# Four fused graph layers on one core: the second layer's preparation spread over the program, and the LSTM's biases as one narrow product

## The chip, the cores and the metric

One core of a Trainium2 chip runs the whole program. The metric is the device time of one execution in microseconds (us), the median of several runs. The engines named below are those of the profile: PE multiplies matrices, DVE, ACT and POOL work on vectors, SP starts transfers. PE writes into eight banks of PSUM (bank_a0 to a3, bank_b0 to b3), from which DVE and ACT read.

## The reference, cut to what matters

The input x has 16 batches of 512 nodes with 128 features, adj is a 512 x 512 matrix. Four layers follow one another, each of the form x = x + layer(relu(layernorm(x))):

```python
# layer 0: eight Euler steps
f = alph * 0.5 * (adj @ h - h) + h @ w_eff - h + x0;  h = h + dt * f
# layer 1: attention on the edges
h = x @ W + b_lin;  scores = (h @ h.T) * adj, where(scores == 0, -1e16, scores);  softmax(scores) @ h + b
# layer 2: graph convolution
A_norm = adj + eye;  deg = A_norm.sum(0) + A_norm.sum(1) - diag(A_norm);  dinv = rsqrt(deg)
A_hat = A_norm * dinv[:, None] * dinv[None, :]
h = relu(batchnorm((A_hat @ x) @ W1.T + b1));  out = batchnorm(h @ W2.T + b2)
# layer 3: two convolutions, then four LSTMs over windows of 1 to 4 nodes
h = relu(adj @ (x @ Wg0 + bg0));  h = relu(adj @ (h @ Wg1 + bg1))
for p in 1..4:  h[last node of each window of p] = last state of LSTM_p over the window
```

In layer 3 the bias can be taken out of the product: adj @ (x @ Wg + bg) is (adj @ x) @ Wg plus the sum of each row of adj times bg.

## The kernel before, in words

All numbers are float32. A product is done in three passes on rounded halves: each operand is split into a rounded part (`hi`, written by ACT) and its rest (`lo`, written by DVE), and lines L42 to L44 multiply hi by hi, lo by hi and hi by lo. So each result that feeds another product goes PE, ACT (`hi`), DVE (`lo`), PE. Each engine takes its instructions in the order in which they are written; semaphores join the engines.

**Phase A** does layers 0 and 1 in nine turns over eight pairs of batches, one after the other on each engine. Turn 0 has only layer 0 of pair 0; turns 1 to 7 are one loop in which layer 0 of pair i (powers, Horner products, `x_t`, `R`) is mixed with layer 1 of pair i - 1 (project, `score`, softmax, transposes of the probabilities, `attend`), and the residual of pair i - 2; turn 8, the final one, has layer 1 of the last pair, and between its steps the preparation of layer 2. The loop's functions are named `turn` on each engine, and the steps in them by the same names on all.

In the final turn the preparation goes as follows. PE transposes the four columns of `adj` (`adj_transposes`, L596), ACT rounds them (`at_hi`, L777), DVE sums them (L994) and writes the rest (`at_lo`, L995). DVE then sums the rows and picks the diagonal (`degrees`, L999 to L1007), POOL raises the sum to the power -0.5, DVE makes four diagonal matrices from it (`diagonal`, L1013), PE turns them into one row that stands on all partitions (`dinv_by_column`, L582). PE transposes the columns of `adj` once more, DVE multiplies each by that row and adds dinv at the diagonal (`scaled`, L1033, L1035), ACT and DVE scale by dinv and split (`ah_t`, L1039). Eight filler products (`keep_warm`, L50) stand in PE's queue before the fourth column.

**Phase B** does layer 2: a block for the convolution with `A_hat` (which opens with 14 filler products), then a block for the second product, in whose later steps DVE prepares the weights and biases of layer 3 (`extra(j)`, j = 6 to 10).

**Phase C** does layer 3. Its head normalises layer 2's output on ACT (`norm_y`), transposes it on PE (`y_transposes`), adds it to X on DVE (`x2`), and runs the first convolution for two streams s0 and s1 of a pair each (`conv_input`, then `agg` on ACT and DVE, then `by_rows`). Four turns follow; each runs the second convolution (`conv_h1`, `by_features`), then ten LSTM steps for both streams in alternation, then `by_rows` of the next turn's pairs. A bias is added by `add_bias` (L1750, L1751), two products of 128 rows: the identity times the hi and the lo part of a bias of 128 x 512. The first convolution of the next turn is put between the LSTM steps, by the table `FILL = {(0, 2): 0, (0, 4): 1, (1, 4): 0, (1, 7): 1}` (stream and step: which of its two batches). The convolution's result stands in bank a1 or b1, which is also the bank of the gate FORGET, so the next step's FORGET has to wait in PE's queue until ACT and DVE have read it (`s.drained`, L1808).

## Time and profile before

| | |
|---|---|
| median of 3 runs | 1119.89 us (1119.88 to 1120.32) |
| the profiled execution's own time | 1120.0 us |
| its span | 1118.0 us |
| PE, DVE, ACT, POOL busy | 91%, 78%, 53%, 8% of the span |

The stages stand in the span like this (us from its start, read from the first instructions of each):

| stage | from | to |
|---|---|---|
| setup | 0 | 55 |
| turn 0 | 55 | 94 |
| loop turns 1 to 7 | 94 | 490.7 |
| final turn | 490.7 | 544.7 |
| phase B, two blocks | 544.7 | 657.75 |
| phase C, head | 657.75 | 700.5 |
| phase C, four turns | 700.5 | 1118.0 |

A busy share over the whole span says little here, since the stages have different limits: an engine's idle time counts only where the end of its stage hangs on it. In a row of the timeline the bracket at the end is the time that the engine was idle just before, with the instruction whose end released it.

### The profile page before, as it was taken

To read this page: it belongs to the slowest core of one execution; us is meant where nothing else is said; L and a number is where in the kernel's file an instruction comes from. 1 tells how busy PE (TensorE), PEld (TensorE's weight loads), DVE (VectorE), ACT (ScalarE), POOL (GpSimd) and SP (SyncE) were. 2 spreads that over 40 slices of the span, in tenths; PEclk is the share of its full clock that TensorE was granted. 3 is DMA by queue.
4 is the path that set the end of the run, shared out by engine and by line. 5 is a ranking of instruction groups with operands and counts; after the bars stand their busy time and mean duration, and the time that the engine had idled before them with its cause. 6 is when DMAs were issued, how large, how long until landed. Compare 5 with 4: busy or idle time off the path is not lost. (4 is left out here: it accounts for less than half of the span.)

```text
span 1118.0 us, 17466 instructions
## 1 busy us (share of the span) xinstructions
PE 1017.4 (91%) x5709; PEld 884.9 (79%) x5709; DVE 874.2 (78%) x2285; ACT 595.4 (53%) x1190; POOL 84.9 (8%) x98
## 2 busy tenths in 40 slices
PE   5898999999999999986899878989998998999886
PEld 4687888898888888874687557869976996898685
DVE  6846888888888887879897876578877877686877
ACT  2325353535353544444355853766576658663863
POOL 0002020202020201011000011000100010000000
PEclk9999999999999999998899989999999999999998
DMA  7000000000000000000200100000000010001001
GB/s 197 1 11 1 1 1 1 1 0 0 0 0 0 0 0 1 0 0 1 67 1 0 11 1 1 1 1 1 14 26 1 1 39 0 1 1 38 1 1 38
DMA packets 27560, 12.80 MB, mean 11 GB/s; under 512 B 7152, under 2 KB 26480, under 8 KB 27504
## 3 DMA queue, kind: packets, MB, share of 16 engines
q1 hardware_dynamic: 27504, 12.09, 4.3%
q8 instruction: 31, 0.51, 0.2%
q14 instruction: 25, 0.20, 0.1%
HBM read 7.89 MB, written 4.19 MB: 11 GB/s over the span
## 5 line engine op out<-in xcount | busy, mean ns | idle before, releaser
L767 ACT ACTIVATE Y<-Y,neg_max 128x512 f32<-128x512 f32 x64 | 46.0, 719 | 96.1 <-DVE neg_max L958 95.8
L1649 ACT ACTIVATE Y<-bank_a,gate_bias 128x512 f32<-128x512 f32 (+2 forms) x156 | 76.1, 566 | 30.3 <-PE bank_a L1786 30.0
L1649 ACT ACTIVATE Y<-bank_b,gate_bias 128x512 f32<-128x512 f32 (+2 forms) x156 | 75.9, 565 | 13.4 <-PE bank_b L1786 12.9
L1655 ACT ACTIVATE Y<-s_c 128x512 f32<-128x512 f32 (+2 forms) x88 | 45.5, 517 | 62.7 <-DVE s_c L1920 45.8
L169 POOL TENSOR_TENSOR ln_rstd<-ln_var,pow_half 128x8 f32<-128x8 f32 (+1 forms) x24 | 39.4, 1641 | 473.1 <-DVE ln_var L163 473.1
L42 PE MATMUL bank_a<-R_hi,x_t_hi 128*128 128x384 f32 x192 | 65.0, 339 | 0.0
L43 PE MATMUL bank_a<-R_lo,x_t_hi 128*128 128x384 f32 x192 | 65.0, 339 | 0.0
L44 PE MATMUL bank_a<-R_hi,x_t_lo 128*128 128x384 f32 x192 | 65.0, 338 | 0.0
L177 ACT ACTIVATE Y<-X,ln_shift,ln_rstd 128x128 f32 (+1 forms) x128 | 51.0, 484 | 15.4 <-POOL ln_shift L171 15.4
L596 PE MATMUL bank_b<-ident,Y 128*128 128x128 f32 x320 | 45.8, 279 | 9.7 <-ACT Y L767 7.1
L740 ACT ACTIVATE x_t_hi<-bank_a 128x512 fp32r<-128x512 f32 x48 | 26.8, 589 | 49.7 <-PE bank_a L596 31.5
L1940 DVE TENSOR_TENSOR Y<-Y 128x258 f32<-128x258 f32 (+3 forms) x88 | 48.3, 549 | 3.0
L1938 DVE TENSOR_TENSOR s_h_hi<-Y 128x512 fp32r<-128x512 f32 (+2 forms) x64 | 35.1, 548 | 19.8 <-ACT Y L1655 17.9
L596 PEld LDWEIGHTS bank_b<-ident,Y 128*128 128x128 f32 x320 | 38.2, 144 | 12.5 <-ACT Y L767 7.5
L755 ACT ACTIVATE probs_t_hi<-bank_b 128x512 fp32r<-128x512 f32 x48 | 27.0, 600 | 33.2 <-PE bank_b L596 33.2
L958 DVE CUSTOM_DVE_ANT_0 Y<-Y 128x512 f32<-128x512 f32 x64 | 42.5, 683 | 0.0
L154 DVE BATCH_NORM_STATS2 ln_stats<-X 128x6 f32 (+1 forms) x192 | 39.3, 277 | 1.2 <-DVE X L932 0.6
L1914 DVE TENSOR_TENSOR Y<-Y 128x258 f32<-128x258 f32 (+2 forms) x48 | 23.9, 498 | 18.1 <-ACT Y L1649 17.9
L42 PE MATMUL bank_a<-x_t_hi,at_hi 128*128 128x256 f32 x128 | 36.7, 287 | 0.9 <-DVE x_t_lo L918 0.9
L42 PE MATMUL bank_a<-x_hi,at_hi 128*128 128x256 f32 x128 | 36.0, 281 | 1.1 <-DVE x_lo L918 1.1
L42 PEld LDWEIGHTS bank_a<-R_hi,x_t_hi 128*128 128x128 f32 x192 | 36.0, 188 | 0.7
L43 PEld LDWEIGHTS bank_a<-R_lo,x_t_hi 128*128 128x128 f32 x192 | 36.0, 188 | 0.7
(434 smaller groups left out, 3465.2 us busy)
## 6 DMA issues: line engine op xcount, KB each, us to landing
X<-in_x_dram SPq DMA_DIRECT2D x16, 256.0 KB, 4.7
out_dram<-X SPq DMA_DIRECT2D x16, 256.0 KB, 2.5
adj_rows<-in_adj_dram SPq DMA_DIRECT2D x1, 1024.0 KB, 6.0
Y<-in_L_gnn_Whh_dram SPq DMA_DIRECT2D x1, 768.0 KB, 8.2
w_raw<-in_L_gnn_W_dram SPq DMA_DIRECT2D x2, 128.0 KB, 2.1
wg_raw<-in_L_gnn_Wg_dram SPq DMA_DIRECT2D x2, 64.0 KB, 1.9
bg_raw<-in_L_gnn_bg_dram SPq DMA_DIRECT2D x2, 64.0 KB, 2.8
w_raw<-in_L_gnn_w_dram SPq DMA_DIRECT2D x1, 64.0 KB, 5.5
```

The source lines that it names most:

```text
L42: pe.matmul(out, w.hi, x.hi, start=start, stop=False, skip_group_check=shared)
L43: pe.matmul(out, w.hi, x.lo, start=False, stop=False, skip_group_check=shared)
L44: return pe.matmul(out, w.lo, x.hi, start=False, stop=stop, skip_group_check=shared)
L154: last = dve.bn_stats(self.stats[:, t, :], self.tile(X, pair, k, b))
L169: pool.tensor_tensor(rstd, self.var[:, :], pow_half[:, :], ALU.pow).then_inc(self.has_rstd, 1)
L177: last = act.activation(self.rows[:, k, b, :], self.tile(X, pair, k, b), ACT.Identity, bias=self.of_tile(self.shift, n, t), scale=self.of_ ...
L596: last = pe.transpose(bank[:, k * P:(k + 1) * P], tile, ident[:, :])
L767: act.activation(probs[:, nt, :], scores[:, nt, :], ACT.Exp, bias=neg_max[:, b, nt:nt + 1], scale=-1.0, accum_out=row_sum[:, b, nt:nt + 1] ...
L958: dve.tensor_tensor_reduce(scores[:, nt, :], scores[:, nt, :], probs[:, nt, :], -1.0, 3.0e38, ALU.add, ALU.min, neg_max[:, b, nt:nt + 1]). ...
L1649: act.activation(dst, src, ACT.Tanh if g == CELL else ACT.Sigmoid, bias=gate_bias[:, p - 1, g:g + 1]).then_inc(s.gates_read, 1)
L1655: act.activation(dst, src, ACT.Tanh).then_inc(s.has_tc, 1)
L1940: dve.tensor_tensor(tc, tc, o, ALU.mult).then_inc(s.has_h, 1)
```

## The change

**The preparation of layer 2.** The sums of the columns and the degrees move into turn 0: PE transposes all four columns there (`column_transposes`), DVE sums them and the rows, POOL makes dinv. In the final turn the columns are transposed only once. `A_hat` is built on PE: each block of `adj` is multiplied by the diagonal matrix of dinv (`scaled_columns`), which scales its columns and transposes it at once, and the identity times that diagonal is added in the same bank; ACT and DVE then split it straight from the bank, with the scale dinv (`scaled_round`, `scaled_rest`). The steps stand between the last pair's steps, from the beginning of the turn on; the eight filler products of the final turn are gone. The last statistics of layer 2's norm come later on DVE, and the first pair's normalised rows (`normalise_dve`) are made in the final turn.

**The loop of phase A.** The first quarter of Horner's first step is put before the second `score`.

**The biases of layer 3.** `add_bias` becomes one product. Its operands have 12 rows (one tile of nodes after the other, for `by_rows`) or 3 rows (for `by_features`), in which the hi and lo parts of the sums and of the bias stand so that one pass gives the three products. DVE prepares them in the block of the second product in eleven steps, on 12 partitions, j = 6 to 13.

**Phase C.** The head is written in another order on PE, ACT and DVE, and its 24 filler products become 16. In the LSTM steps that are followed by a piece of convolution, `agg` comes earlier on ACT (before the copies of the even states, both of which now follow step 2 of s1) and on DVE (right after the state, before the next cell), and PE takes the gate FORGET last where it has to wait, and first at the second step of a window otherwise.

```diff
-                def adj_transposes(fills):
-                    for f in fills:
-                        if f >= A_BANKS:
-                            pe.wait_ge(l_drained, f - A_BANKS + 1)
-                        transpose_tiles(banks_0[f % A_BANKS],
-                                        [adj_rows[:, nt, (f % SCALED) * P:(f % SCALED + 1) * P] for nt in range(KT)]).then_inc(l_filled, 1)
+                def column_transposes():
+                    for k in range(KT):
+                        transpose_tiles(banks_1[k], [adj_rows[:, nt, k * P:(k + 1) * P] for nt in range(KT)]).then_inc(l_filled, 1)
...
-                def dinv_by_column():
+                def scaled_columns(k):
                     pe.wait_ge(has_diag_dinv, 1)
-                    pe.wait_ge(l_drained, DINV_FILL - A_BANKS + 1)
-                    for k in range(KT):
-                        last = pe.matmul(banks_0[DINV_FILL % A_BANKS][:, k * P:(k + 1) * P], ones_f, diag_dinv[:, k, :],
-                                         start=True, stop=True)
+                    bank = l_slot(SCALED + k)
+                    for nt in range(KT):
+                        out = bank[:, nt * P:(nt + 1) * P]
+                        last = pe.matmul(out, adj_rows[:, nt, k * P:(k + 1) * P], diag_dinv[:, nt, :], start=True, stop=nt != k)
+                        if nt == k:
+                            last = pe.matmul(out, ident[:, :], diag_dinv[:, nt, :], start=False, stop=True)
                     last.then_inc(l_filled, 1)
...
+                    if zero:
+                        horner(i, 0, (0,))
+                    if one:
                         score(j, 1)
                     if zero:
-                        horner(i, 0, range(KT))
...
+                        horner(i, 0, (1, 2, 3))
...
-                def scaled(ks):
-
+                def scaled_rest(ks):
                     for k in ks:
...
-                    if two:
+                    if two and zero:
                         dve.wait_ge(o_drained, PAIR * j + 1)
                         ln2.statistics(dve, X, j - 1, j - 1)
...
+                        ln2.normalise_dve(dve, X, 0, 0, rows)
                     if one:
                         attention(j, 1)
...
                 def add_bias(bank, n):
 
-                    pe.matmul(bank[:, :], ones_diag[:, :], bias.hi[:, n, :], start=True, stop=False, skip_group_check=True)
-                    pe.matmul(bank[:, :], ones_diag[:, :], bias.lo[:, n, :], start=False, stop=False, skip_group_check=True)
+                    part, whole = (sums_by_tile[:, :], bias_by_tile[:, :]) if n == 0 else (biases[0:3, 1, :], sums[0:3, :])
+                    pe.matmul(bank[:, :], part, whole, start=True, stop=False, skip_group_check=True)
...
-                    for g in gates_of(t):
+                    held = ahead and (s.number, n - 1) in FILL
+                    for g in sorted(gates_of(t), key=lambda g: g == FORGET and (1 if held else -1 if t == 1 else 0)):
...
                 y_transposes(range(0, Y_HEAD))
-                keep_warm(pe, bank_a[3], ident, 24)
+                keep_warm(pe, bank_a[3], ident, 16)
                 conv_input(s0, 0, 0)
-                y_transposes(range(5, 7))
-                conv_input(s1, 0, 0)
-                y_transposes(range(7, 9))
+                y_transposes(range(5, 8))
                 pe.wait_ge(s0.drained, 1)
                 conv_input(s0, 0, 1)
-                y_transposes(range(9, 11))
+                y_transposes(range(8, 10))
+                conv_input(s1, 0, 0)
+                by_rows(s0, 0)
                 pe.wait_ge(s1.drained, 1)
                 conv_input(s1, 0, 1)
-                y_transposes(range(11, 13))
-                by_rows(s0, 0)
-                y_transposes(range(13, 14))
+                y_transposes(range(10, 14))
                 by_rows(s1, 0)
```

Three places show what the change does to an engine's queue. The lines of the kernel after stand a few higher than those of before (L596 is L602, L42 is L43, L1628 is L1669, L1649 is L1690, L1655 is L1696, L1660 is L1701, L1857 is L1905).

The first place is PE's queue at the beginning of the final turn. Before, after the transposes of the first three columns of `adj`:

```order
L596 MATMUL bank_b<-ident,Y 128x128 x4
L596 MATMUL bank_a<-ident,Y 128x128 x4
L596 MATMUL bank_b<-ident,Y 128x128 x4
L50 MATMUL bank_b<-ident 128x128 x8
L596 MATMUL bank_a<-ident,adj_rows 128x128 x4
L42 MATMUL bank_b<-hn_t_hi,w_l_hi 128x512
```

And in the changed kernel:

```order
L602 MATMUL bank_b<-ident,Y 128x128 x4
L602 MATMUL bank_a<-ident,adj_rows 128x128 x4
L602 MATMUL bank_a<-ident,w_raw 128x128 x4
L587 MATMUL bank_a<-Y,adj_rows 128x128
L589 MATMUL bank_a<-Y,ident 128x128
L587 MATMUL bank_a<-Y,adj_rows 128x128 x3
L602 MATMUL bank_a<-ident,Y 128x128 x4
L602 MATMUL bank_b<-ident,Y 128x128 x4
L587 MATMUL bank_a<-Y,adj_rows 128x128 x2
L589 MATMUL bank_a<-Y,ident 128x128
L587 MATMUL bank_a<-Y,adj_rows 128x128 x2
L43 MATMUL bank_b<-hn_t_hi,w_l_hi 128x512
```

The fourth column, the weights and the first scaled column (L587, L589) have moved ahead of the two transposes of the last pair's input (`bank_a<-ident,Y`, `bank_b<-ident,Y`), the second scaled column ahead of the projection (`w_l_hi`).

The second place is ACT's queue in an LSTM turn, around step 2 of stream s0, the first that is followed by a piece of convolution. `s0_c` is the cell, whose tanh ACT takes; `s0_agg_hi` is the rounded result of the convolution; `by_class_hi` is the copy of the even states; the rows with gate_bias are the gates. Before:

```order
L1655 ACTIVATE Y2<-s0_c 128x512
L1660 ACTIVATE s0_by_class_hi<-s0_h_hi 128x86x6
L1628 ACTIVATE s0_agg_hi<-bank_a1 128x512
L1649 ACTIVATE Y2<-bank_b0,gate_bias 128x512
L1649 ACTIVATE Y2<-bank_b2,gate_bias 128x512
L1649 ACTIVATE Y2<-bank_b3,gate_bias 128x512
L1655 ACTIVATE Y2<-s1_c 128x512
L1660 ACTIVATE s1_by_class_hi<-s1_h_hi 128x86x6
L1649 ACTIVATE Y2<-bank_a0,gate_bias 128x512
```

And in the changed kernel:

```order
L1696 ACTIVATE Y2<-s0_c 128x512
L1669 ACTIVATE s0_agg_hi<-bank_a1 128x512
L1690 ACTIVATE Y2<-bank_b0,gate_bias 128x512
L1690 ACTIVATE Y2<-bank_b2,gate_bias 128x512
L1690 ACTIVATE Y2<-bank_b3,gate_bias 128x512
L1696 ACTIVATE Y2<-s1_c 128x512
L1701 ACTIVATE s0_by_class_hi<-s0_h_hi 128x86x6
L1701 ACTIVATE s1_by_class_hi<-s1_h_hi 128x86x6
L1690 ACTIVATE Y2<-bank_a0,gate_bias 128x512
```

The rounding of the convolution stands one copy earlier, and both copies stand together ahead of the gates of s0's step 3 (`bank_a0`).

The third place is PE's queue in the head of phase C, from the last product of s0's first batch on. Before:

```order
L44 MATMUL bank_a1<-at_hi,s0_f_lo 128x512
L1857 MATMUL bank_b0<-ident,Y2 128x128 x4
L1857 MATMUL bank_a0<-ident,Y2 128x128 x4
L42 MATMUL bank_b1<-at_hi,s1_f_hi 128x512
L43 MATMUL bank_b1<-at_lo,s1_f_hi 128x512
L44 MATMUL bank_b1<-at_hi,s1_f_lo 128x512
```

And in the changed kernel:

```order
L45 MATMUL bank_a1<-at_hi,s0_f_lo 128x512
L1905 MATMUL bank_b0<-ident,Y2 128x128 x4
L1905 MATMUL bank_a0<-ident,Y2 128x128 x4
L1905 MATMUL bank_b0<-ident,Y2 128x128 x4
L43 MATMUL bank_a1<-at_hi,s0_f_hi 128x512
L44 MATMUL bank_a1<-at_lo,s0_f_hi 128x512
L45 MATMUL bank_a1<-at_hi,s0_f_lo 128x512
```

Behind s0's first batch stood s1's first, into another bank (b1); now it is s0's second, into the bank (a1) from which ACT and DVE first have to read the first batch. s1's first comes after it.

## Rows read from the trace of the kernel before

**Rows 1.** Windows: us of the stretch, busy time (and count) of each engine, PEclk, DMA

```profile
94.00:490.70 396.70, 387.03 (x2335) 349.60 (x2334) 331.82 (x1031) 189.74 (x432) 52.76 (x52) 1.00 0.00 0
490.70:544.70 54.00, 32.48 (x175) 26.36 (x173) 45.86 (x130) 24.46 (x51) 7.19 (x7) 0.87 0.00 1
657.75:700.50 42.75, 35.80 (x215) 31.16 (x216) 29.77 (x111) 18.16 (x27) 7.64 (x12) 0.88 0.00 1
...
735.00:762.00 27.00, 22.04 (x96) 18.44 (x97) 19.41 (x35) 16.68 (x28) 0.00 (x0) 0.94 0.00 1
944.00:970.30 26.30, 21.29 (x92) 17.51 (x91) 17.53 (x26) 16.94 (x29) 0.00 (x0) 0.94 0.00 1
```

**Rows 2.** Waits of PE, whole span: total us, times, longest

```profile
PE bank_a L42 <- DVE s_agg_lo L1895: 15.0, 6, 3.5
PE bank_b L42 <- DVE probs_t_lo L941: 8.9, 8, 2.0
```

**Rows 3.** Timeline of PE, start of turn 0: start, duration, instruction, idle before

```profile
54.97 1.06 PE L596 MATMUL bank_a<-ident,Y 128*128 128x128 f32 x8 [2.72 <-DVEq L1129]
```

**Rows 4.** Timeline of PE and of DVE in a loop turn, around the second score

```profile
243.03 0.50 PE L42 MATMUL bank_b<-h_t_hi 128*128 128x512 f32 x1 [0.97 <-DVE probs_t_lo L941]
...
240.89 1.42 DVE L918 TENSOR_TENSOR x_lo<-Y,x_hi 128x256 fp32r<-128x256 f32 x4
```

**Rows 5.** Timelines of the final turn: ACT, DVE, then PE

```profile
502.21 0.60 ACT L777 ACTIVATE at_hi<-bank_a 128x512 fp32r<-128x512 f32 x1 [4.91 <-PE bank_a L596]
...
503.33 0.69 DVE L939 SCALAR_TENSOR_TENSOR hn_t_lo<-bank_a,hn_t_hi 128x512 fp32r<-128x512 f32 x1 [6.04 <-ACT hn_t_hi L755]
...
517.03 2.28 DVE L999 TENSOR_REDUCE rows_sum<-adj_rows 128x4 f32<-128x2048 f32 x1
...
520.65 1.25 DVE L941 TENSOR_TENSOR probs_t_lo<-bank_b,probs_t_hi 128x512 fp32r<-128x512 f32 x2
...
523.02 0.86 DVE L1013 TENSOR_SCALAR Y<-ident,dinv 128x128 f32<-128x128 f32 x4
...
529.98 0.42 DVE L1019 TENSOR_TENSOR m_lo<-bank_a,m_hi 128x256 fp32r<-128x256 f32 x1
...
535.89 0.67 DVE L941 TENSOR_TENSOR probs_t_lo<-bank_b,probs_t_hi 128x512 fp32r<-128x512 f32 x1
...
538.24 0.63 PE L42 MATMUL bank_b<-probs_t_hi,hn_t_hi 128*128 128x512 f32 x1
```

**Rows 6.** Timeline of PE, start of phase B

```profile
544.73 4.99 PE L50 MATMUL bank_b<-ident 128*128 128x128 f32 x28 [1.56 <-PEq L552]
```

**Rows 7.** Timelines of the head of phase C: PE, then ACT

```profile
673.54 0.50 PE L42 MATMUL bank_a<-at_hi,s_f_hi 128*128 128x512 f32 x1 [4.13 <-DVE s_f_lo L1888]
...
678.77 0.48 PE L42 MATMUL bank_b<-at_hi,s_f_hi 128*128 128x512 f32 x1
...
682.44 0.48 PE L42 MATMUL bank_a<-at_hi,s_f_hi 128*128 128x512 f32 x1
...
676.54 2.92 ACT L1697 ACTIVATE Y<-Y,bn 128x512 f32<-128x512 f32 x4
```

**Rows 8.** Timeline of PE, the two products of a bias

```profile
709.02 0.40 PE L1750 MATMUL bank_a<-bias_hi,ones_diag 128*128 128x512 f32 x1
709.25 0.40 PE L1751 MATMUL bank_a<-bias_lo,ones_diag 128*128 128x512 f32 x1
```

**Rows 9.** Timelines of the second LSTM turn: PE, then ACT, then DVE

```profile
843.71 0.51 PE L42 MATMUL bank_a<-s_h_hi,ah_t_hi 128*128 128x512 f32 x1 [3.48 <-DVE s_agg_lo L1895]
...
864.72 0.40 PE L42 MATMUL bank_a<-s_by_class_hi,ah_t_hi 128*128 128x344 f32 x1 [1.52 <-DVE s_agg_lo L1895]
...
838.99 1.18 ACT L1660 ACTIVATE s_by_class_hi<-s_h_hi 128x516 fp32r<-128x516 f32 x1
839.95 0.64 ACT L1628 ACTIVATE s_agg_hi<-bank_a 128x512 fp32r<-128x512 f32 x1
...
847.10 2.42 ACT L1649 ACTIVATE Y<-bank_a,gate_bias 128x512 f32<-128x512 f32 x4 [2.92 <-PE bank_a L1786]
```

More of the change, by code:

```diff
@@ L679, in turn @@
                         x0_transposes(i)
+                    if not one:
+                        column_transposes()
+                    if zero:
                         m_powers(i, 0)
@@ L685, in turn @@
                         out_transposes(j - 1, 1)
+                    if final:
+                        adj_transposes(range(A_BANKS, KT))
+                        weight_transposes()
+                        scaled_columns(0)
                     if one:
@@ L863, in add_b, with turn @@
                     last.then_inc(has_xb, 1)
-                def turn(i, one, two, ahead, final=False):
+                def turn(i, one, two, ahead):
                     if one:
@@ L873, in turn @@
                         ln2.scales(pool, pow_half, i - 2)
-                    if final:
+                    if not one:
                         pool.wait_ge(has_deg, 1)
@@ L1049, in turn @@
                             power_rest(i, f)
+                    if not one:
+                        columns_sum()
                     if ahead:
@@ L1056, in turn @@
                         power_rest(i, 3)
+                    if not one:
+                        degrees()
+                    if final:
+                        adj_rest(range(A_BANKS, KT))
+                        weights_rest()
                     if one:
@@ L1090, in turn @@
                         rest_of_probs(j, 0)
-                    if final:
-                        diagonal()
                     if one:
@@ L1121, in turn @@
                     if final:
-                        scaled(range(2, KT))
+                        ln2.normalise_dve(dve, X, 0, 0, rows)
                     if one:
@@ new lines, in extra @@
+                            dve.scalar_tensor_tensor(sums[:, :], as_f32(sums_lo[:, :]), masks[:, KT + 2:KT + 3], sums_part[:, :],
+                                                     ALU.mult, ALU.add)
+                            for k in range(KT):
+                                last = dve.tensor_scalar(l3["bias_by_tile"][:, k * D:(k + 1) * D], as_f32(biases[:, 0, :]), masks[:, k:k + 1], None, ALU.mult)
+                            last.then_inc(has_bias, 1)
+                        if j == W + 4:
+                            dve.wait_ge(has_bias, 5)
+                            for k in range(KT):
+                                last = dve.tensor_scalar(tile_part[:, k, :], as_f32(sums[:, k * P:(k + 1) * P]), masks[:, k:k + 1], None, ALU.mult)
+                            last.then_inc(has_bias, 1)
@@ L1806, in lstm_step @@
                             pe.wait_ge(s.gates_read, READS * u + before[users[-1]] + gates_of(UNITS[users[-1]][1]).index(g) + 1)
-                        if ahead and g == FORGET and (s.number, n - 1) in FILL:
+                        if held and g == FORGET:
                             pe.wait_ge(s.drained, 4 * (u + 1) + FILL[s.number, n - 1] + 1)
@@ L1940, in lstm_h @@
                     dve.tensor_tensor(tc, tc, o, ALU.mult).then_inc(s.has_h, 1)
+                    if piece is not None:
+                        agg(s, u + 1, AGG_0, 0, (piece,))
                     if between:
@@ L2014, in turn @@
                             early = following
-                        lstm_h(s, u, n, early)
-                        if ahead and (s.number, n) in FILL:
-                            agg(s, u + 1, AGG_0, 0, (FILL[s.number, n],))
+                        lstm_h(s, u, n, early, FILL.get((s.number, n)) if ahead else None)
                         if n == UN - 1:
```

246 lines of the change are left out of this document (135 added, 111 removed).

## The prediction, made before the result was known

> **What bounds the kernel now.** I read the windows by stage first [rows 1]. In the seven loop turns PE is busy 387.03 of 396.7 us, so PE is the limit and only its gaps are to be had. In the final turn PE is busy 32.48 of 54 us and DVE 45.86: DVE sets the end. In the head of phase C nobody is busy for the whole time (PE 35.8, DVE 29.8, ACT 18.2 of 42.75, PEclk 0.88): that is a chain of waits. The LSTM turns come last: PE leads there too, with gaps.
>
> Second, the waits of PE [rows 2] say which gaps these are: 15.0 us in six waits for `s_agg_lo`, two in each of three LSTM turns, and 8.9 us in eight waits for `probs_t_lo`. Third come the timelines around each of them [rows 3 to 9].
>
> **Turn 0.** PE works there without a gap, so added PE work is path. The change adds 16 transposes; eight took from 54.97 to 55.79 before the next instruction could start, with a record of 1.06 [rows 3]. I take 16 x 0.107 = **+1.7**. DVE's share (four sums, and the degrees, 3.6 us where they stood, 517.03 to 520.65 [rows 5]) goes between roundings that wait for PE's powers; I price it at nothing, at worst one rounding late, +0.7.
>
> **The loop.** In each turn PE stands 0.97 us before the second score, because a bank is still being read by DVE's `probs_t_lo` [rows 4]. The twelve Horner products that now come first need `x_lo`, which DVE writes from 240.89 on in four pieces, done by 242.31; PE was free at 242.06. They have 256 columns, half of those that follow at 0.23 [rows 8], so they take 12 x 0.12 = 1.4 us, by which time the bank is free. Seven turns: 7 x 0.97 = **-6.8**. If the score's delay of 0.4 reached the softmax of DVE and came back to PE, it would be 7 x 0.4 less, -4.0; 0 if the wait only moves.
>
> **The final turn.** I followed DVE's and ACT's order by hand.
> - ACT stands 4.91 us until 502.21 for the fourth column of `adj`, which PE has behind the eight fillers; the last pair's rounding `hn_t_hi` is behind it on ACT, and DVE waits 6.04 us for that, until 503.33 [rows 5]. ACT had been free since 497.30, when it wrote the pair's input. After the change the column is ahead of the pair's transposes; these are 16 records, twice rows 3, and end near 499.0, so DVE's `hn_t_lo` starts at 499.1: -4.2. The second and third scaled column on PE's path before the first score give back 0.2: -4.0 at the first softmax.
> - After the first softmax DVE did the degrees (517.03) and then `probs_t_lo` (520.65). The 3.6 us are also what PE and ACT need to transpose and round, so taking the degrees away gives nothing by itself, and the statistics that now stand there fit in. The diagonal (0.86 from 523.02) goes: -4.9 at the second softmax.
> - From the end of that softmax (529.98) to the second `probs_t_lo` (535.89) it was 5.9 us, with the weights' rest and two scaled columns in between; now it is the same 3.6 of transposing and rounding: -2.3 more.
> - The second two scaled columns stood after the last `probs_t_lo`, beside PE's `attend`; they cost 0.4 there.
>
> That is -7.6. PE ran the end of `attend` with records of 0.63 [rows 5], where others have 0.40 [rows 8]: the granted clock of the stretch is 0.87 [rows 1], so it had dropped to the lower level, 1.2 GHz of 2.4, on a turn with long waits. If PE's shorter waits keep it up, six or seven products are 0.2 shorter, and some 1.4 us more are saved. I take **-8.0** (-9.5 to -3.5; the upper end is the head start at `hn_t` alone, with everything behind it bound by PE and ACT).
>
> **Phase B.** It opens with 28 records of filler in 4.99 us [rows 6], at the lower clock, and the first convolution stands behind them, so the rows that are now ready earlier gain nothing unless the clock is up: 28 x 0.107 = 3.0, so up to -2. I take **-0.3**. In the second block DVE's preparation more than doubles in instructions, on 12 partitions; PE leads that block and needs none of it before phase C: **0**. No row shows such narrow instructions; at worst one step is late by as much as the small ones of the degrees took, 519.3 to 520.65 [rows 5]: +1.3.
>
> **The head of phase C.** s0's first batch is earlier: it waited 4.13 us for `s_f_lo` until 673.54 [rows 7], and now s0's norm no longer waits for s1's statistics, which is worth 2.7 us. But see what is behind it in PE's queue. Before, s1's first batch (678.77) filled the time until s0's second (682.44) was allowed. Now s0's second is next, and it needs ACT's `agg`, which in ACT's queue is behind four `norm_y` (2.92 us from 676.54) and s1's split, and that split is itself later by some 2 us, since s1's norm has moved back on DVE. By hand ACT is there at 681.5, DVE's rest is done at 682.8: PE stands from 675.2 to 682.8 and the clock drops. Behind that everything is still to do: three convolutions of 12 products (2.8 each at 0.23), about 1.6 more while the clock is low (the stretch from 673.54 to 678.77 took 5.23, that of the same work from there to 682.44 took 3.67), both `by_rows`, eight batches of transposes. That is 22 us, to 705.0, where the head had ended at 700.5 [rows 1]. **+4.4**; +2.8 if the clock stays up, and -3 if ACT reaches `agg` as early as before.
>
> **The biases.** 32 products go, at 0.23 apart [rows 8]. In `by_features` two of four in a turn lie on PE's path (the others stand before a wait that ends when it ends), in `by_rows` DVE's last states end the turn as much as PE does: 4 x 0.47 = **-1.9**.
>
> The row beside this: products of 128 rows follow each other at 0.23 whatever bank they go to [rows 8], and no row shows a product of 12 or 3 rows between them. A restart after a wait makes a record of 0.51 of one of 0.40, 0.11 more [rows 8, 9]. By the Trainium skill, page "TensorEngine Tiling (Array Packing)", section "Tiling Modes", a change of the tiling mode, not just of the tile, drains the engine; nothing here shows whether a 12-row operand is such a change. If it is, 64 changes at 0.11 are +7.0 instead of -1.9. By the whole pitch of a product, 0.23, they would be +14.7.
>
> **The LSTM turns.** Take the second turn [rows 9]. PE wants the gate FORGET of s0's step 3 from 840.2 on and stands until 843.71, and the gates ACT and DVE wait for stand behind it.
> - ACT does the copy of 1.18 us (838.99) first, `agg` at 839.95; DVE's `s_agg_lo` then sits behind a cell that waits for ACT's gates. After the change ACT rounds at 839.0, DVE follows the state directly: done at 841.1 instead of 843.7, and PE has OUTPUT (0.7) to do before FORGET. The recurrent part of the step followed six products later, 843.71 + 0.11 + 6 x 0.23 = 845.2; it starts at 841.9: 3.3 earlier for PE.
> - ACT now has both copies (1.18, 1.15) ahead of these gates, and takes them at 844.3 instead of 847.10: only 2.8 earlier for the chain.
> - The same order removes the second wait (1.52 until 864.72) too, since DVE takes the piece before the cell there as well: by hand step 5's recurrent part begins 5.2 earlier than it did, and from there PE has no gap to the end of the turn. The number agrees with the waits' total, 15.0 / 3 = 5.0 and two restarts of 0.11 [rows 2, 9].
>
> Three turns at 5.2 are -15.6. In the first and third, after these waits, PEclk is 0.94 over 27 us [rows 1], which by the share is 0.06 x 27 = 1.6 us of work lost at the lower level in each; I take 1.5 twice. Together **-18.5**. The bounds: if ACT's two copies decide and the second wait comes back, 3 x 2.8 = -8.4; all waits gone and the clock too, -20. I stay near the upper end because both waits have the same cause, and PE has other work ready.
>
> **The sum.** 1.7 - 6.8 - 8.0 - 0.3 + 4.4 - 1.9 - 18.5 = -29.4 against the profiled execution's own 1120.0 (span 1118.0, 2 us around it; the median of the runs, 1119.89, is the same to 0.1): **1091 us**.
>
> **The rivals.**
> - *ACT takes over in the LSTM turns.* For it: ACT's two copies are already the last thing before the gates in my own schedule, 0.5 later than PE. Against it: ACT stood idle 2.92 before them [rows 9]. Then -8.4 instead of -18.5: 1101.
> - *The freed time in phase A comes back as another wait.* For it: DVE is busy 84% in loop and 85% in the final turn [rows 1], so a later piece may be late next. Half of 14.8 (6.8 and 8.0) is lost: 1098.
> - *The narrow products drain PE*, the rule above, as a mechanism of this kernel: at every bias the next product starts 0.11 to 0.23 late, twice. 1091 + 8.9 = 1100, or 1108 at the full pitch.
> - *Slower: the clock of PE falls in the head of phase C and does not come back soon.* The head's new wait of 7.6 us is longer than the 4.13 before [rows 7], and the fillers before it are fewer. A product at half the clock takes twice the time, 512 columns 0.43 instead of 0.21. To undo the 29 and reach slower it takes 32 us more, that is 32 us of work at the full clock done at half: it decides from there on, about a third of the first turn. Then 1123 or more; that whole turn, of some 100 us, would give 1190. Against it: the head fell to the lower level before too, and its next stretch was already faster (5.23, then 3.67, above). The Trainium skill, page "TensorE: Matmul & The Clock Gate", section "HAM oscillation — how this bites in real kernels", says that waits between bursts can start every burst at the low clock; the trace agrees for single bursts only (PEclk 0.94 around the LSTM's waits).
> - *The order doesn't do what it says*: the waits for `s_agg_lo` are really for something else, and only -6.8 - 8 + 4.4 + 1.7 = -9 is left: 1111.
>
> **How the numbers follow.** My forecast, 1085 to 1098 by its own bounds, has 0.46. ACT as the limit 0.20, phase A giving half back 0.12, drains 0.06, the wait for another reason 0.05, an even better one (head at -3, clock up everywhere: 1080) 0.06, slower by the clock 0.03, and 0.02 for a mixture that ends at no change. About 0.2% (2.2 us) is what a measurement of this kernel can tell from no change. The range 1080 to 1109 leaves out the slow case, no change, the other reason and the better half of the better one, some 0.13. Faster 0.95, same 0.02, slower 0.03.
>
> **What would show it.** Right: in the loop no PE wait of 0.97 for `probs_t_lo`; phase B begins near 531.6 (544.7, less 6.8 and 8.0, plus 1.7); waits for `s_agg_lo` in the first two LSTM pieces of each turn under 1 us; a PE wait of about 7 us between s0's first and second batch in the head. Wrong: a bank wait moved to Horner, a DVE row without idle time from the second softmax to the end, gates of ACT that wait for the copies by more than 0.5 us, or a gap after each narrow product.

## The result, and the profile after

The changed kernel took **1106.12 us** (median of 4 runs, 1104.29 to 1108.54), beside 1120.11 (4 runs, 1119.88 to 1124.49) for the kernel before: a ratio of **0.9863** [0.9836, 0.9889]. It is faster, as forecast, and the time lies in the range, but outside the forecast's own bounds (1085 to 1098): the gain is 14.0 us where 29 were forecast (1120 to 1091). The profiled execution took 1106.15, its span is 1104.3.

The stages are cut at the same instructions in both traces:

| stage | before, us | after, us | change | forecast |
|---|---|---|---|---|
| to the first projection of turn 1 (added transposes) | 109.22 | 110.63 | +1.4 | +1.7 |
| loop turns, from there to the final turn | 381.45 | 372.96 | -8.5 | -6.8 |
| final turn of phase A | 54.06 | 44.77 | -9.3 | -8.0 |
| phase B | 113.88 | 118.12 | +4.2 | -0.3 |
| head of phase C | 41.93 | 48.45 | +6.5 | +4.4 |
| LSTM turns, to the end | 417.46 | 409.37 | -8.1 | -20.4 |
| sum | 1118.0 | 1104.3 | -13.7 | -29.4 |

Against the forecast 15.7 us are missing. The largest difference, 12.3, is in the last row; phase B lacks 4.5 and the head 2.1, and phase A gave 3.3 more than forecast. These are the windows of the trace after, from one loop turn to the third LSTM turn (us of the stretch, busy time and count of PE, PEld, DVE, ACT, POOL, then PEclk, DMA share, GB/s; PEld is PE's loading of a first operand, PEclk the granted clock as a share of 2.4 GHz), which answer to [rows 1]:

```profile
165.80:221.00 55.20, 55.09 (x336) 50.09 (x335) 48.10 (x155) 27.66 (x63) 8.04 (x8) 1.00 0.00 1
483.59:528.36 44.77, 29.82 (x175) 24.41 (x174) 38.91 (x116) 23.19 (x51) 6.22 (x6) 0.91 0.00 1
528.36:610.06 81.70, 76.38 (x345) 64.07 (x345) 61.83 (x140) 42.24 (x65) 3.54 (x3) 0.94 0.09 24
...
646.48:694.93 48.45, 37.56 (x197) 31.09 (x197) 30.60 (x113) 18.05 (x28) 7.36 (x8) 0.82 0.00 1
694.93:797.13 102.20, 101.30 (x560) 86.62 (x559) 79.72 (x166) 69.69 (x138) 2.83 (x5) 0.98 0.00 1
797.13:899.62 102.49, 102.23 (x561) 88.66 (x560) 84.44 (x178) 69.60 (x140) 4.87 (x7) 0.97 0.04 12
899.62:1002.16 102.54, 102.29 (x562) 88.55 (x560) 78.11 (x137) 68.92 (x137) 1.58 (x2) 0.97 0.04 11
```

Look at the LSTM turns: PE is busy 102.23 of 102.49 us. The waits are gone, and yet a turn takes only 1.5 to 4.5 us less than before (106.68, 104.03, 105.09). In the second turn PE has eight instructions fewer than before and is busy for 3.7 us more; this is that turn before:

```profile
807.22:911.25 104.03, 98.50 (x569) 87.27 (x568) 82.67 (x173) 69.72 (x138) 3.70 (x5) 1.00 0.04 11
```

So PE has become slower at its own work. That the waits are gone is confirmed by this line, which answers to the first of [rows 2]:

```profile
PE bank_a L43 <- DVE s_agg_lo L1941: 7.7, 4, 6.9
```

Of these 7.7 us 6.93 are one wait in the head; 0.8 is left in the LSTM turns, of 15.0. The wait for `probs_t_lo` fell from 8.9 to 0.3.

The timeline of the trace after, at the places of [rows 3, 5, 6, 7, 9], in order of time (start, duration, engine, instruction, idle before):

```profile
55.53 0.60 PE L602 MATMUL bank_a<-ident,adj_rows 128*128 128x128 f32 x4
55.96 1.47 PE L602 MATMUL bank_b<-ident,adj_rows 128*128 128x128 f32 x12
57.19 0.48 PE L43 MATMUL bank_a<-m_hi,x_hi 128*128 128x512 f32 x1
...
492.09 0.68 DVE L949 SCALAR_TENSOR_TENSOR hn_t_lo<-bank_a,hn_t_hi 128x512 fp32r<-128x512 f32 x1
...
521.79 0.47 PE L43 MATMUL bank_b<-probs_t_hi,hn_t_hi 128*128 128x512 f32 x1 [0.33 <-DVE probs_t_lo L951]
522.09 0.39 PE L44 MATMUL bank_b<-probs_t_lo,hn_t_hi 128*128 128x512 f32 x1
...
528.36 6.21 PE L51 MATMUL bank_b<-ident 128*128 128x128 f32 x28 [1.57 <-PEq L551]
534.32 0.49 PE L43 MATMUL bank_a<-ah_t_hi,f_in_hi 128*128 128x512 f32 x1
...
599.40 0.79 PE L43 MATMUL bank_b<-m_hi 128*128 128x512 f32 x1 [2.21 <-DVE m_lo L1294]
...
670.48 0.79 PE L43 MATMUL bank_a<-at_hi,s_f_hi 128*128 128x512 f32 x1 [6.93 <-DVE s_agg_lo L1941]
...
831.66 0.50 PE L43 MATMUL bank_a<-s_h_hi,ah_t_hi 128*128 128x512 f32 x1 [0.26 <-DVE s_agg_lo L1941]
```

Turn 0's sixteen transposes took 55.53 to 57.19 = 1.66. From the final turn's start (490.67, now 483.59) `hn_t_lo` comes after 8.50 us instead of 12.66, so -4.2, as worked out. `attend` runs with records of 0.39 to 0.40 where [rows 5] shows 0.63, so its clock is up now. Phase B opens with 28 fillers of 6.21 instead of 4.99. At 599.40 a wait of 2.21 is followed by a record of 0.79, where before the same wait (2.21, too) was followed by one of 0.50. In the head the wait is 6.93, and in the LSTM turn one of 3.48 [rows 9] has become 0.26.

The change is not needed for the difference at 599.40. `rows12` and `feat3` below have the same code up to the end of phase B, and in their profiled runs this row differs in the same way. The row before, that of `rows12` and that of `feat3`:

```profile
614.53 0.50 PE L42 MATMUL bank_b<-m_hi 128*128 128x512 f32 x1 [2.21 <-DVE m_lo L1287]
...
599.58 0.80 PE L44 MATMUL bank_b<-m_hi 128*128 128x512 f32 x1 [2.21 <-DVE m_lo L1295]
...
599.60 0.50 PE L44 MATMUL bank_b<-m_hi 128*128 128x512 f32 x1 [2.21 <-DVE m_lo L1295]
```

Now the place where PE loses its time. Around a bias in `by_features`, trace after:

```profile
805.35 0.40 PE L45 MATMUL bank_b<-at_hi,s_h_lo 128*128 128x512 f32 x1
805.68 0.50 PE L1798 MATMUL bank_a<-sums,biases 3*128 3x512 f32 x1
806.11 0.50 PE L43 MATMUL bank_a<-s_agg_hi,m_hi 128*128 128x512 f32 x1
806.45 0.39 PE L44 MATMUL bank_a<-s_agg_lo,m_hi 128*128 128x512 f32 x1
```

The distances are 0.33, 0.43 and 0.34 us where products of 128 rows have 0.23 [rows 8]: 0.10, 0.20 and 0.11 more, **0.41 per narrow product**, with no wait shown. And the end of a turn, in `by_rows`:

```profile
891.02 0.50 PE L1798 MATMUL bank_b<-bias_by_tile,sums_by_tile 12*128 12x512 f32 x1
891.45 0.33 PE L43 MATMUL bank_b<-m_hi,s_agg_hi 128*128 128x128 f32 x1
891.62 0.28 PE L44 MATMUL bank_b<-m_lo,s_agg_hi 128*128 128x128 f32 x1
891.73 0.27 PE L45 MATMUL bank_b<-m_hi,s_agg_lo 128*128 128x128 f32 x1
...
893.08 0.79 PE L1798 MATMUL bank_b<-bias_by_tile,sums_by_tile 12*128 12x512 f32 x1
893.79 0.47 PE L43 MATMUL bank_b<-m_hi,s_agg_hi 128*128 128x128 f32 x1
894.07 0.41 PE L44 MATMUL bank_b<-m_lo,s_agg_hi 128*128 128x128 f32 x1
894.28 0.41 PE L45 MATMUL bank_b<-m_hi,s_agg_lo 128*128 128x128 f32 x1
```

The same products follow each other at 0.11 after the first bias and at 0.21 after the second, though PE has not waited in between. Windows of the trace after, just before and behind the step:

```profile
885.00:892.60 7.60, 7.60 (x56) 6.59 (x55) 6.42 (x13) 3.45 (x10) 0.00 (x0) 1.00 0.01 2
892.80:899.60 6.80, 6.80 (x31) 6.25 (x31) 5.59 (x12) 1.75 (x5) 2.07 (x3) 0.50 0.03 10
```

PEclk goes from 1.00 to 0.50, that is from 2.4 to 1.2 GHz, in the middle of a stretch in which PE is busy all the time. It happens in the same way at 995.2 to 1002.4, and in the head at 691.4 to 698.3, there shortly behind a wait of 0.58 us; the trace before has no such stretch at the end of a turn.

### The profile page after: what moved, and what is told of

Its sections match the earlier page's. It is cut to its first block and busy times, and to the rows that moved or that the text cites. A ratio compares the mean times of both kernels' runs of the same rounds, so it can differ in the third digit from the quotient of the medians.

```text
span 1104.3 us, 17405 instructions
## 1 busy us (share of the span) xinstructions
PE 1028.2 (93%) x5677; PEld 886.8 (80%) x5677; DVE 874.0 (79%) x2292; ACT 592.5 (54%) x1189; POOL 85.3 (8%) x98
## 5 line engine op out<-in xcount | busy, mean ns | idle before, releaser
L1690 ACT ACTIVATE Y<-bank_a,gate_bias 128x512 f32<-128x512 f32 (+2 forms) x156 | 75.8, 564 | 12.0 <-PE bank_a L1833 11.7
L1696 ACT ACTIVATE Y<-s_c 128x512 f32<-128x512 f32 (+2 forms) x88 | 45.5, 517 | 68.3 <-DVE s_c L1966 49.9
L1690 ACT ACTIVATE Y<-bank_b,gate_bias 128x512 f32<-128x512 f32 (+2 forms) x156 | 75.9, 566 | 8.9 <-PE bank_b L1833 8.1
L43 PE MATMUL bank_a<-R_hi,x_t_hi 128*128 128x384 f32 x192 | 65.0, 339 | 0.0
L602 PE MATMUL bank_b<-ident,Y 128*128 128x128 f32 x320 | 45.4, 278 | 11.5 <-ACT Y L778 6.7
L602 PEld LDWEIGHTS bank_b<-ident,Y 128*128 128x128 f32 x320 | 37.8, 144 | 14.0 <-ACT Y L778 7.2
L43 PE MATMUL bank_a<-x_t_hi,at_hi 128*128 128x256 f32 x128 | 37.3, 291 | 0.9 <-DVE x_t_lo L928 0.9
L1259 ACT ACTIVATE Y<-bank_b,b_col 128x512 f32 (+1 forms) x32 | 21.9, 690 | 29.6 <-PE bank_b L45 29.5
L43 PE MATMUL bank_a<-x_hi,at_hi 128*128 128x256 f32 x128 | 36.6, 286 | 1.1 <-DVE x_lo L928 1.1
L43 PEld LDWEIGHTS bank_a<-R_hi,x_t_hi 128*128 128x128 f32 x192 | 36.0, 188 | 0.7
```

What stands on the lines that cost most here:

```text
L43: pe.matmul(out, w.hi, x.hi, start=start, stop=False, skip_group_check=shared)
L602: last = pe.transpose(bank[:, k * P:(k + 1) * P], tile, ident[:, :])
L1690: act.activation(dst, src, ACT.Tanh if g == CELL else ACT.Sigmoid, bias=gate_bias[:, p - 1, g:g + 1]).then_inc(s.gates_read, 1)
L1696: act.activation(dst, src, ACT.Tanh).then_inc(s.has_tc, 1)
```

## The experiments

The theory: the narrow products of the biases, those with 3 or 12 rows, cost what is missing, by late starts of PE (called restarts below) on both sides and by the clock. The main rival: the new order of the LSTM steps gives back less than forecast, or the head does. Three sets of runs were made on three chips, where the kernel before took 1121.73, 1120.56 and 1120.79; ratios are against these, and differences between kernels of different sets are good to some 3 us, as the intervals of the ratios show. "128-row kernel" is `w128` below.

**The same biases with operands of 128 rows** (`w128`; the added rows are zero):

```diff
+PAD = 128
-    sums=sb(late, "sums", [BIAS_ROWS, N], F32R)
+    sums=sb(late, "sums", [PAD, N], F32R)
...
+    for zeros in (sums, l3["bias_one"], l3["sums_by_tile"], l3["bias_by_tile"]):
+        dve.memset(as_f32(zeros), 0.0)
...
-    part, whole = (sums_by_tile[:, :], bias_by_tile[:, :]) if n == 0 else (biases[0:3, 1, :], sums[0:3, :])
+    part, whole = (sums_by_tile[:, :], bias_by_tile[:, :]) if n == 0 else (l3["bias_one"][:, :], sums[:, :])
```

> The changed kernel, but the operands of the bias products are filled with rows of zeros up to 128 rows: still one product for a bias, of full height. Drain theory (a product of 12 or 3 rows between products of 128 rows restarts PE on both sides; in the changed kernel's trace it costs 0.10 before, 0.20 on itself and 0.11 after): the pitch around a bias is 0.23 again, and 32 x 0.40 = 12.8 us go where PE leads; with the lower clock after the narrow products gone too (some 3 us in each of two turns), 1106 becomes 1088 to 1094. Clock theory alone (the narrow products cost nothing but the clock falls by chance of its phase): 1103 to 1107. Rival, the wait has moved to ACT: no change, 1106.

Measured: **1091.86** (1089.96 to 1092.46), ratio 0.9730 [0.9704, 0.9757], 14.3 less than the changed kernel and within 1 us of the time that had been forecast for that. The timeline around a bias, and the windows of the head and the first three LSTM turns of this kernel:

```profile
801.45 0.40 PE L46 MATMUL bank_b<-at_hi,s_h_lo 128*128 128x512 f32 x1
801.68 0.40 PE L1802 MATMUL bank_a<-sums,bias_one 128*128 128x512 f32 x1
801.92 0.39 PE L44 MATMUL bank_a<-s_agg_hi,m_hi 128*128 128x512 f32 x1
```

```profile
645.88:692.77 46.89, 36.21 (x196) 31.41 (x197) 30.36 (x112) 17.91 (x27) 7.37 (x8) 0.79 0.00 1
692.77:793.23 100.46, 98.33 (x560) 86.25 (x559) 79.68 (x167) 69.82 (x138) 2.63 (x5) 0.99 0.00 1
793.23:891.27 98.04, 96.57 (x562) 85.63 (x560) 82.40 (x173) 69.00 (x138) 3.69 (x5) 1.00 0.04 12
891.27:989.17 97.90, 96.57 (x561) 85.59 (x560) 78.16 (x139) 69.25 (x138) 2.98 (x4) 1.00 0.04 12
```

The distances are 0.23 again, and PEclk is 1.00 in the second and the third turn. In the head the clock falls here too, behind the last `by_rows`, for 3.4 us; PE had waited 0.97 us ahead of it. The second turn's PE work is 96.57 instead of 102.23 us for the same products. From the head's end to the last instruction it is 397.73 us, 19.7 less than before; 20.4 were forecast for the LSTM turns and the biases together. So nearly all of the missing 12.3 us was in the form of twelve and three rows, and the new order gives about what it was said to give.

**64 rows** (`w64`; as above with `PAD = 64`):

> The same with 64 rows. If any height under 128 is another mode of PE, the pitch around a bias stays at 0.33, 0.43, 0.34 as with 12 rows, and the time stays near 1106. If the cost comes from the small number of rows, it is nearer to that of 128 rows, about 1095.

One run: 1097.71. The restarts are there at full size (0.33, 0.43, 0.34), but the clock stays up to the end of the turn; a part of the timeline and a window of this kernel:

```profile
802.65 0.40 PE L46 MATMUL bank_b<-at_hi,s_h_lo 128*128 128x512 f32 x1
802.98 0.50 PE L1802 MATMUL bank_a<-sums,bias_one 64*128 64x512 f32 x1
803.41 0.50 PE L44 MATMUL bank_a<-s_agg_hi,m_hi 128*128 128x512 f32 x1
803.75 0.40 PE L45 MATMUL bank_a<-s_agg_lo,m_hi 128*128 128x512 f32 x1
```

```profile
885.00:893.70 8.70, 8.70 (x67) 7.77 (x67) 8.01 (x14) 3.32 (x7) 0.85 (x1) 1.00 0.01 2
```

So the two effects come apart: against the 128-row kernel the restarts alone are +5.9 here, and the other 8.4 up to the changed kernel go with the clock. The split rests on one run of this kernel, but the clock of the traces agrees with it: read in windows of 1 us, the changed kernel works at the lower level for 6.8 us at each of the three places behind `by_rows`, the 128-row kernel for 3.4 us at the first and not at all at the others. That is 17.1 us more at half the clock, an estimated loss of 8.5 us.

**12 rows in `by_rows` alone, and 3 rows in `by_features` alone** (`rows12`, `feat3`; on the 128-row kernel):

```diff
-    part, whole = (sums_by_tile[:, :], bias_by_tile[:, :]) if n == 0 else (l3["bias_one"][:, :], sums[:, :])
+    part, whole = (sums_by_tile[0:BIAS_ROWS, :], bias_by_tile[0:BIAS_ROWS, :]) if n == 0 else (l3["bias_one"][:, :], sums[:, :])   # rows12
+    part, whole = (sums_by_tile[:, :], bias_by_tile[:, :]) if n == 0 else (biases[0:3, 1, :], sums[0:3, :])   # feat3
```

> One product of 128 rows (zeros below) for the biases of by_features, but 12 rows for those of by_rows, as in the changed kernel. Against the version with 128 rows everywhere (1091.86). If the low clock after by_rows comes from the 12-row products there, it is back in two or three of the four by_rows, 3 us each, and with their own pitch of 0.3 to 0.4 too much, four in a turn of which some 1.1 us were idle before, the time is 1099 to 1103. If the clock falls by chance or by the products of by_features, it is 1093 to 1096.

> The other half: 3 rows in by_features, 128 rows in by_rows. If the low clock belongs to by_rows, none after it, and only the drains of four products in a turn remain, of which 0.4 us were idle before: 4 x 4 x 0.40 less the idle time, 1093 to 1098. If the drains of by_features cause the low clock later in the turn, 1099 or more.

`rows12` took 1107.55 (5 runs, 1102.54 to 1109.17), ratio 0.9886 [0.9871, 0.9901]: +15.7 on the 128-row kernel (17.5 by the two ratios), as much as both narrow forms together. `feat3` took 1095.67 (1095.16 to 1100.83), 0.9792 [0.9770, 0.9814]: +3.8 (6.9 by the ratios). The profile of `rows12`, of its fastest run, has the lower clock behind the `by_rows` of the head and of all three turns, and PE does not wait in those of the turns; that of `feat3` has it behind the one in the head alone, like the 128-row kernel. The place of a drop in `rows12`:

```profile
892.80 0.33 PE L44 MATMUL bank_b<-m_hi,s_agg_hi 128*128 128x128 f32 x1
892.97 0.33 PE L45 MATMUL bank_b<-m_lo,s_agg_hi 128*128 128x128 f32 x1
893.10 0.41 PE L46 MATMUL bank_b<-m_hi,s_agg_lo 128*128 128x128 f32 x1
893.31 0.41 PE L44 MATMUL bank_b<-m_hi,s_agg_hi 128*128 128x128 f32 x1
```

Added up, 15.7 + 3.8 is more than 14.3; the runs of `rows12` alone are 6.6 apart, so the two can't be added to better than that. What is shown: at the ends of the turns the clock is lost by the products of `by_rows`.

**32 rows in `by_rows`** (`rows32`; as `rows12` with `[0:32, :]`, 20 of them zero):

> As the run with 12 rows in by_rows and 128 in by_features, but 32 rows, 20 of them zeros. If the low clock after by_rows comes from how few rows the operand's instruction has, 32 rows show less of it than 12, between 1095 and 1107. If it comes from the share of the rows that hold something other than zero, it is as with 12 rows, 1107, and the 64 and 128 rows of zeros should have shown it too. If it comes from the change of the mode alone, 1107 as well.

1108.48 (1105.63 to 1113.42), 0.9883 [0.9866, 0.9901]: like 12 rows. In its profile, of its slowest run, the clock falls behind the `by_rows` of the head and of two of the three turns. So it isn't the number 12. These are its windows on both sides of a drop:

```profile
788.00:795.00 7.00, 7.00 (x54) 6.31 (x53) 5.82 (x12) 3.77 (x10) 0.00 (x0) 1.00 0.00 1
795.20:805.00 9.80, 9.80 (x41) 8.69 (x41) 6.16 (x12) 2.58 (x5) 1.84 (x2) 0.50 0.01 3
```

**A second product per bias, of 128 rows** (`two128`; on the 128-row kernel, its first operand zero), which takes back the saving of 32 products and nothing else:

```diff
     pe.matmul(bank[:, :], part, whole, start=True, stop=False, skip_group_check=True)
+    pe.matmul(bank[:, :], l3["none"][:, :], whole, start=False, stop=False, skip_group_check=True)
```

> Two products of 128 rows for a bias, as in the kernel before, the second with an operand of zeros. Against the version with one product: 32 x 0.23 = 7.4 us slower at most, since what stands behind DVE's last states at the turn's end hides some; the prediction's size for the dropped products is 1.9, half of it a quarter of that. By the drain theory this one is still faster than the changed kernel: 1094 to 1100.

1093.72 (1091.58 to 1094.98), 0.9756 [0.9729, 0.9783]: +1.9, the size of the term "The biases". The two intervals overlap: by the ratios it is +2.9, give or take some 4, so neither the sign nor the exact size is sure.

**The old order of the LSTM steps** (`noorder`; on the 128-row kernel: ACT's copies, `agg` on both engines and the gate FORGET where they were):

```diff
-    if ahead and (s.number, n) in FILL:
-        agg(s, u + 1, AGG_0, 0, (FILL[s.number, n],))
-    if n == 2 and s is s1:
-        copy_evens(s0, u, hi_of)
-        copy_evens(s1, u, hi_of)
+    if n == 2:
+        copy_evens(s, u, hi_of)
     if n == 3:
         ...
+    if ahead and (s.number, n) in FILL:
+        agg(s, u + 1, AGG_0, 0, (FILL[s.number, n],))
...
-    for g in sorted(gates_of(t), key=...):
+    for g in gates_of(t):
...
-    lstm_h(s, u, n, early, FILL.get((s.number, n)) if ahead else None)
+    lstm_h(s, u, n, early)
+    if ahead and (s.number, n) in FILL:
+        agg(s, u + 1, AGG_0, 0, (FILL[s.number, n],))
```

> 128 rows everywhere, but the order of the LSTM steps as in the kernel before: agg after the copies on ACT and after the next cell on DVE, FORGET third. The prediction's step for the LSTM turns says 18.5 (5.2 in each of three turns and 3 of clock): 1110 against 1091.86. Its rival, ACT's two copies as the limit, says 8.4: 1100.

1115.80 (6 runs, 1113.11 to 1118.29), 0.9951 [0.9936, 0.9967]: **+23.9**, where the forecast's term is 18.5, with 20 as its upper bound. The waits of [rows 9] are back at the same length, and behind the first the clock is down (a record of 0.80). The waits of PE, and two rows of its timeline:

```profile
PE bank_a L44 <- DVE s_agg_lo L1944: 21.5, 7, 6.4
```

```profile
837.80 0.80 PE L44 MATMUL bank_a<-s_h_hi,ah_t_hi 128*128 128x512 f32 x1 [3.49 <-DVE s_agg_lo L1944]
...
861.43 0.40 PE L44 MATMUL bank_a<-s_by_class_hi,ah_t_hi 128*128 128x344 f32 x1 [1.52 <-DVE s_agg_lo L1944]
```

21.5 less the head's 6.4 is 15.1, the 15.0 of [rows 2]. The clock costs more here than in the kernel before: between 700 and 1100 us of the span it is at the lower level for 27 us in this trace and for 10 in that one.

**The old order of the loop** (`noloop`; on the 128-row kernel):

```diff
-                    if zero:
-                        horner(i, 0, (0,))
                     if one:
                         score(j, 1)
                     if zero:
-                        horner(i, 0, (1, 2, 3))
+                        horner(i, 0, range(KT))
```

> 128 rows everywhere, but the first quarter of Horner's first step back behind the second score. The prediction's step for the loop says 6.8 (0.97 in seven turns); the turns of the two traces are 1.18 apart, which is 8.3: 1099 to 1100 against 1091.86. If the turns got shorter for another reason, under 1095.

1100.13 (1099.93 to 1101.15), 0.9819 [0.9803, 0.9836]: +8.3 (10.0 by the ratios), about 7 x 1.18, the difference of a loop turn between the traces before and after (56.38 and 55.20). In its own trace the turns take 56.37 to 56.45, in that of the 128-row kernel 55.17 to 55.20.

**The head's wait taken away** (`headfix`; on the changed kernel, ACT's `agg` of s0 ahead of `norm_y(12..)` and s1's split, DVE's rest ahead of s1's norm):

```diff
-                split_input(streams[1], 0)
-                norm_y(range(12, B))
-                s0, s1 = streams
-                agg(s0, 0, AGG_0, 0, (0,))
+                s0, s1 = streams
+                agg(s0, 0, AGG_0, 0, (0,))
+                norm_y(range(12, B))
+                split_input(streams[1], 0)
...
-                s1.ln.normalise_dve(dve, X, pair_of(s1, 0), 0)
-                x2(range(6, 7))
-                split_input(s1, 0)
-                agg(s0, 0, AGG_0, 0, (0,))
+                agg(s0, 0, AGG_0, 0, (0,))
+                s1.ln.normalise_dve(dve, X, pair_of(s1, 0), 0)
+                x2(range(6, 7))
+                split_input(s1, 0)
```

> The changed kernel with the head of phase C mended at one place: ACT rounds s0's first convolution before the last four rows of layer 2 and before s1's split, and DVE takes its rest before s1's norm. By the prediction's step for the head PE's wait of 6.93 us for s_agg_lo before s0's second batch shrinks to under 1.5 us, and the head is 5 to 7 us shorter: 1099 to 1101. Rival: s1's path is late next and PE waits there, at most 2 us are gained.

1097.52 (1096.19 to 1101.16), 0.9795 [0.9763, 0.9827]: -8.6 against the changed kernel (-7.6 by the two ratios). The window of its head, cut as above:

```profile
643.90:685.40 41.50, 35.91 (x197) 29.71 (x197) 30.32 (x113) 18.21 (x28) 7.36 (x8) 0.88 0.00 1
```

41.50 instead of 48.45: the 6.93 of the wait are the whole difference. Phase B, whose code is the changed kernel's, is 3 us shorter in this trace too, which belongs to the run and not to the edit (see the account of phase B below).

**Both remedies, and fewer fillers** (`best1`: 128 rows and the head's order; `best2`: besides, the fillers ahead of phase B cut from 28 records to 8):

```diff
-                    keep_warm(pe, bank_b[0], ident, 14)
+                    keep_warm(pe, bank_b[0], ident, 4)
```

> 128 rows everywhere and the mended head together. If the two gains (14.3 and 8.6) are independent: 1083. If the shorter head of before only hid in the low clock after it, of which the 128 rows have already taken a part: 1085 to 1087.

> The last one with 4 instead of 14 filler products at the start of phase B. Its first operand is ready at 530.7 in the trace with 128 rows, while the fillers end at 534.3. If PE then runs the first products at the lower clock for about as long as the fillers did, it still gains 2 us: 1081. Rival, the clock is late for longer without the fillers: 1084 to 1086.

`best1`: 1085.27 (1085.02 to 1086.60), 0.9688 [0.9673, 0.9702]. `best2`: **1082.64** (5 runs, 1081.80 to 1084.86), 0.9665 [0.9652, 0.9678], the fastest version here: 3.35% under the kernel before and about 2% under the changed one. How much of the last 2.6 us the fillers are is not shown: the intervals overlap, and in the two profiled runs 2.0 us lie ahead of the first projection of turn 1 (112.59 and 110.60), where the kernels are the same, while phase B is 0.8 shorter (114.77 and 113.95).

## Why the prediction was only half right

- **Turn 0: right** (1.66 for 1.7). DVE's new sums cost nothing that the stage shows, but it shows no more than some 2 us: with the same code it ends between 110.54 and 112.59 in the profiled runs.
- **The loop: right, a little small.** -1.18 a turn instead of -0.97. The restart after a wait, 0.11 by [rows 8, 9], had been left out here; another 0.1 isn't explained. `noloop` gives it back, turn by turn.
- **The final turn: right, near its better bound**: -9.3 for -8.0, with -9.5 as the bound; by its own terms it is 7.6 and 1.4 if `attend` keeps the clock, and the records of 0.39 show that it does.
- **Phase B: wrong by 4.5, most of it the clock of the run.** The fillers took 1.2 more, since all of them ran at the lower clock; the first block lost 1.5 behind a wait as long as before; the second 1.5, where the prediction had 0, at worst 1.3. The 128-row kernel has 117.51 us here too (528.37 to 645.88), so the biases' form is not the cause. But profiled runs with the same code differ: `headfix` has 115.17 where the changed kernel has 118.12, and of the 128-row kernel's relatives with its phase B, `rows12` has 117.50, `feat3` 114.73 and `noloop` 114.77. So some 3 us come and go with the granted clock from one execution to another, and the prediction had no term for that. The second block is longer in all of them, by 0.7 us and more; the cause of that is open.
- **The head: right.** The wait forecast as "about 7 us", for ACT's `agg` behind four `norm_y` and a split, is there at 6.93, and `headfix` removes it by exactly that step. The stage lost 6.5 instead of 4.4; the 128-row kernel loses 5.0 (46.89 for 41.93), so most of the rest is the four narrow products of the first `by_rows`.
- **The LSTM turns: right in the mechanism.** All waits went (15.0 to 0.8), and the stage with 128-row biases is 19.7 shorter for a forecast of 20.4. `noorder` gives 23.9 back, more than the term's upper bound of 20; in its trace the clock is low for longer than in the kernel before, which goes the same way. The rival with ACT as the limit fell: ACT has its gates at 834.75, straight behind both copies, and PE waits for nothing longer than 0.26 there.
- **The biases: this is the step that failed.** It let 32 products go at 0.23, counted eight of them as PE's path and came to -1.9, and `two128` agrees for products of 128 rows. In the form that the change has, the step is +12.4 (-1.9 and 14.3): it priced a narrow product like one of 128 rows, which no row had shown, and the sign that it named for this, a gap after each narrow product, is what came. The rival of the drain named the right place: products of 3, 12, 32 and 64 rows cost 0.34 to 0.41 us each in late starts. The Trainium skill, page "TensorEngine Tiling (Array Packing)", section "Tiling Modes", says that a change of the tiling mode, not just of the tile, drains TensorE. The late starts agree with that; that fewer rows than 128 are another mode is not shown otherwise. The rival's lower price, 0.11 a change, was too low by half, since it was taken from a restart behind a wait: the two changes of a product cost 0.41, near its upper price of 0.23 each. But not all of that is on the path (28 products behind the head would be 11.5; `w64` shows 4.7 from there to the end, 5.9 in all), so it is luck that its 1108 is near the measured time. What no rival held is the other part, the clock: at the ends of the turns it falls behind `by_rows` with 12 and 32 rows, with PE busy throughout, and doesn't with 64 or 128.
- **The rival of the slower clock** had its chance put in the wrong place: behind the head's wait, where the lower level lasted 3.9 us (670.48 to 674.39). It came behind the narrow products of the head and of two turns instead, for about 7 us each. It also took the distance at the full clock as 0.21; the rows have 0.23, and 0.43 at the lower one (599.99 to 600.42 in the trace after).

The 1091.86 of the 128-row kernel is no proof of every term: phase A's surplus of 3.3 and phase B's deficit, 3.9 in that kernel's profiled run, happen to cancel nearly.

Open: why 12 and 32 rows lower the clock and 64 don't; whether 64 rows do so in other runs; and what decides from one execution to another whether phase B's clock falls.

## What to carry to other kernels

Dropping a product from a row of TensorE products pays only if the ones that stay have the same form: price a product with few rows by the distances on both sides of it, and pad its operands with zero rows to 128 where memory allows. When waits go and PE's busy time rises with the same count of instructions, read the records' distances and the granted clock before looking for another wait. Before a difference between two traces' stages is laid to an edit, see how far the stage differs between runs of the same code (phase B, 3 us). A new order of three engines' queues can be worked out to within some us, but who stands behind the moved step (here s0's `agg` behind s1's work) has to be looked for in each queue.

## What the runs showed of the hardware

- A product with fewer rows amid products of 128 rows makes PE start it and the next ones late: by 0.10, 0.20 and 0.11 us among products of 512 columns (3 and 64 rows). Ahead of twelve products of 128 columns it is 0.34 us in all (1.91 us from one bias to the next with 12, 32 and 64 rows, 1.57 with 128).
- With a product of 12 or 32 rows ahead of every twelve of `by_rows`, the granted clock fell from 1.00 to 0.50 for 3 to 10 us at most ends of turns, without any wait of PE; with 128 rows there it stayed at 1.00 (1107.55 and 1108.48 against 1091.86 us), and in the one run with 64 rows too.
- The same wait of 2.21 us, in the same code, left the clock up in one execution (a record of 0.50, `feat3`) and down in another (0.80, `rows12`).
